# A running sum moved from VectorE to TensorE and ScalarE, and broadcast constants read from PSUM

**Profiler page.** One profiled execution on the slowest core, in us unless ns is written; L12 is line 12 of the kernel. 1 busy time (PEld: TensorE's weight loads), 2 busy tenths in 40 slices (PEclk: granted clock), 3 DMA queues, 4 the chain that ended last, 5 costly groups with the idle time before them and its releaser, 6 DMA issues. The chain is left out here.

```text
span 7043.9 us, 110103 instructions
## 1 busy us (share of the span) xinstructions
PE 5450.6 (77%) x21867; PEld 3056.4 (43%) x21868; DVE 4771.9 (68%) x10130; ACT 1761.9 (25%) x4758; POOL 3336.0 (47%) x3240
## 2 busy tenths in 40 slices
PE   1667658999999999999995488888756567676665
PEld 0212123444444444444442466666433355555564
DVE  5999976888888888878875266777721235555554
ACT  0000002222222222222221000000101147777772
POOL 1000006555555555555552377777100057777771
PEclk9555559999999999999997577777877768889986
DMA  2222228888888888888882244444166633333330
GB/s 66 97 96 96 96 85 180 185 183 183 182 183 182 185 184 183 183 183 183 184 184 60 56 102 98 101 101 101 47 229 229 229 85 91 87 90 87 89 90 14
DMA packets 769771, 928.19 MB, mean 132 GB/s; under 512 B 220176, under 2 KB 514861, under 8 KB 769354
## 3 DMA queue, kind: packets, MB, share of 16 engines
q1 hardware_dynamic: 665764, 736.38, 39.9%
q0 software_dynamic: 103856, 190.18, 12.4%
HBM read 754.70 MB, written 171.39 MB: 131 GB/s over the span
## 5 line engine op out<-in xcount | busy, mean ns | idle before, releaser
L626 POOL DMA_INDIRECT gx<-tab_dup,idx x784 | 834.5, 1064 | 1170.4 <-DMA idx<-in_idx 931.8
L1655 POOL DMA_INDIRECT gx<-tab_q,idx x784 | 912.8, 1164 | 959.0 <-DMA idx<-in_idx 723.7
L633 POOL DMA_INDIRECT gq<-tab_q,idx x784 | 741.1, 945 | 855.1 <-PE bank L658 674.6
L667 PE MATMUL bank<-z,cv 128*128 128x512 f32 (+1 forms) x1960 | 957.4, 602 | 0.0
L981 POOL DMA_INDIRECT gx<-tab,idx x784 | 750.2, 957 | 407.8 <-issue 232.3
L667 PE MATMUL bank<-z,ck 128*128 128x512 f32 (+1 forms) x1960 | 931.7, 612 | 0.0
L1353 PE MATMUL bank<-adj_hot,adj_lo_hot 128*128 128x400 f16 x1568 | 574.3, 519 | 260.9 <-DVE adj_hot L1333 260.9
L1673 PE MATMUL bank<-vw,oe 128*128 (+1 forms) x1640 | 440.6, 356 | 354.6 <-issue 219.6
L767 DVE TENSOR_TENSOR z<-bank,sh 128x2560 f32<-128x2560 f32 x196 | 553.7, 2825 | 195.1 <-PE bank L650 195.1
L1027 PE MATMUL bank<-msg,oh 128*96 128x260 f32 x1824 | 622.6, 501 | 46.3 <-DVE msg L1191 45.4
L667 PEld LDWEIGHTS bank<-z,ck 128*128 128x128 f32 (+1 forms) x1960 | 339.5, 188 | 578.4 <-issue 578.4
(11 more groups left out here) (387 smaller groups left out, 9279.3 us busy)
## 6 DMA issues: line engine op xcount, KB each, us to landing
sh<-in_sh SPq DMA_DIRECT2D x196, 640.0 KB
ablk<-adj SPq DMA_DIRECT2D x36, 3200.0 KB, 19.1
sh<-in_sh SPq DMA_DIRECT2D x196, 512.0 KB
adj<-adj_acc SPq DMA_DIRECT2D x392, 200.0 KB, 1.9
dT<-dloc_row SPq DMA_DIRECT2D x401, 192.0 KB
rows<-o SPq DMA_DIRECT2D x196, 272.0 KB, 3.8
rst<-reset_add SPq DMA_DIRECT2D x196, 256.0 KB, 3.3
rows<-gx SPq DMA_DIRECT2D x196, 136.0 KB, 3.0
```

Of the source, the lines that this page charges most:

```text
L626: nc.gpsimd.indirect_dma_start(out=gx[:, par, j, :], out_offset=None, in_=tab_dup, in_offset=bass.IndirectOffsetOnAxis(ap=idx[:, r, j:j + ...
L633: nc.gpsimd.indirect_dma_start(out=gq[:, par, j, :], out_offset=None, in_=tab_q, in_offset=bass.IndirectOffsetOnAxis(ap=idx[:, r, CH + j:C ...
L667: mm = nc.tensor.matmul(bankx[:], coef[r, j, :], z[r, par, j, :], start=(j == first), stop=(j == last))
L1655: nc.gpsimd.indirect_dma_start(out=gx[:, q, c, :], out_offset=None, in_=tab_q, in_offset=bass.IndirectOffsetOnAxis(ap=index, axis=0)).then ...
```

**Starting point.**

| what | value |
|---|---|
| median of three runs | 7049.02 us (7038.74 to 7051.17) |
| profiled execution | 7045.71 us, span 7043.9 us |
| busy over the span | PE 77%, DVE 68%, POOL 47%, PEld 43%, ACT 25% |
| 155 to 1000 us (adjacency) | 845.00 us: PE 575.13, PEld 166.22, DVE 838.94, ACT 2.58, POOL 0.00 busy; granted clock 0.53, 95 GB/s |
| 6000 to 6500 us (in the last edge stage) | 500.00 us: PE 347.05, DVE 282.85, ACT 358.99, POOL 397.42 busy; granted clock 0.90 |
| ScalarE's 128 x 512 f32 copy out of PSUM, L1699 | 593 ns mean |

**Task.**

```
def _L2(x, edge_index, ...):              # three rounds
    agg = segment_sum(h[src], dst)        # done as h times a dense adjacency count matrix
    z = (1 + eps[l]) * h + agg
    z = relu(relu(z @ W1[l].T) @ W2[l].T)
    h = batch_norm(z)

def _L3(x, edge_index, edge_attr, ...):
    msg = concat([x[src], x[dst], edge_attr])        # per edge
    m = msg @ W1 + b1
    m = silu((m - mean(m)) * rsqrt(var(m) + eps) * gamma + beta)
    m = m @ W2 + b2
    agg = segment_sum(m, dst)
    return x + mlp(concat([x, agg]))
```

**Change tried.** In `build_adjacency` the sum of a step no longer runs on VectorE. A fifth product, the f32 identity times the `acc` buffer of the step before, is added into the same PSUM bank after the four f16 products, and ScalarE copies the bank to `acc`. Where a new group begins, the product takes a fifth `acc` buffer that holds zeros; its number comes from a table `slot_i` that VectorE makes once, and TensorE's sequencer loads one entry per step. In `layer3_edges`, gamma, beta and the first 96 columns of `ramp_f` are copied once into PSUM bank 4, and three VectorE operations read them there.

```diff
@@ -1227,7 +1227,10 @@
                 base = sb(ctx, "adj_base", [P, P], F16)
                 lo_hot = sb(ctx, "adj_lo_hot", [P, RING, CH, P], F16)
                 hot = sb(ctx, "adj_hot", [P, RING, CH, GW], F16)
-                acc = sb(ctx, "adj_acc", [P, RING, GW])
+                acc = sb(ctx, "adj_acc", [P, RING + 1, GW])
+                turn_i = sb(ctx, "adj_turn_i", [1, VB * P], I32)
+                slot_f = sb(ctx, "adj_slot_f", [1, VB * P])
+                slot_i = sb(ctx, "adj_slot_i", [1, VB * P], I32)
                 iota, rows_in, keys_ok, turned, emptied, diag_ok, spread_ps = (S(n) for n in (
                     "iota_ready", "rows_read", "edge_ok", "turned", "emptied", "tmp_ok", "xT"))
                 load_all([(prev[:], a["dst_prev"].partition_broadcast(P))])
@@ -1237,6 +1240,7 @@
                         nc.gpsimd.iota(tcount[:], pattern=[[1, T]], base=0, channel_multiplier=0).then_inc(iota.h, 1)
                         nc.gpsimd.iota(vcol[:], pattern=[[P, VB]], base=0, channel_multiplier=1).then_inc(iota.h, 1)
                         nc.gpsimd.iota(ramp_i[:], pattern=[[1, GW]], base=1, channel_multiplier=0).then_inc(iota.h, 1)
+                        nc.gpsimd.iota(turn_i[:], pattern=[[1, VB * P]], base=RING - 1, channel_multiplier=0).then_inc(iota.h, 1)
                         pool.wait_ge(keys_ok.h, keys_ok.at(1))
                         for k in range(VB):
                             nc.gpsimd.indirect_dma_start(
@@ -1247,7 +1251,7 @@
                     @block.vector
                     def _(dve):
                         chain(dve, nc.vector.memset(ones[:], 1.0))
-                        dve.wait_ge(iota.h, iota.at(3))
+                        dve.wait_ge(iota.h, iota.at(4))
                         chain(dve, nc.vector.tensor_copy(ramp[:], ramp_i[:]))
                         chain(dve, nc.vector.tensor_scalar(base[:], ramp[:, 0:P], -1.0, None, ALU.add))
                         chain(dve, nc.vector.tensor_scalar(prev[:], prev[:], 4, None, ALU.arith_shift_right))
@@ -1309,7 +1313,7 @@
                         for n in range(2 * CH):
                             act.wait_ge(turned.h, turned.at(n + 1))
                             nc.scalar.activation(key[:, n // CH, n % CH, :], bank[n % 2][:, 0:VB * P], ACT.Copy).then_inc(emptied.h, 1)
-                iota.passed(3)
+                iota.passed(4)
                 keys_ok.passed(2)
                 rows_in.passed(16 * VB)
                 diag_ok.passed(VB)
@@ -1319,10 +1323,15 @@
 
                 hot_ok, acc_ps, acc_ok = S("hid_ok"), S("k_ps"), S("kw_ok")
                 put = [S(f"adj_put{r}") for r in range(RING)]
+                slot_ok = S("adj_slot_ok")
                 with nc.Block() as block:
                     @block.vector
                     def _(dve):
-                        chain(dve, nc.vector.memset(acc[:, RING - 1, :], 0.0))
+                        chain(dve, nc.vector.tensor_scalar(turn_i[:], turn_i[:], RING - 1, None, ALU.bitwise_and))
+                        chain(dve, nc.vector.tensor_scalar(slot_f[:], turn_i[:], float(-RING), None, ALU.add))
+                        chain(dve, nc.vector.tensor_tensor(slot_f[:], slot_f[:], same[0:1, :], ALU.mult))
+                        chain(dve, nc.vector.tensor_scalar(slot_i[:], slot_f[:], float(RING), None, ALU.add))
+                        nc.vector.memset(acc[:], 0.0).then_inc(slot_ok.h, 1)
 
                         def body(v, r, i):
                             if known_lt(v, VIS):
@@ -1332,16 +1341,7 @@
                                     nc.vector.tensor_scalar(lo_hot[:, r, j, :], base[:], key[:, 1, j, bass.ds(v, 1)], None, ALU.is_equal)
                                     ins = nc.vector.tensor_scalar(hot[:, r, j, :], ramp[:], key[:, 0, j, bass.ds(v, 1)], None, ALU.is_equal)
                                 ins.then_inc(hot_ok.h, 1)
-                            if known_ge(v, 1):
-                                b, c = (r - 1) % RING, (r - 2) % RING
-                                dve.wait_ge(acc_ps.h, acc_ps.at(v))
-                                if known_ge(v, RING + 1):
-                                    dve.wait_ge(put[b].h, put[b].at((i if r else i - 1) * 16))
-                                if known_ge(v, 2):
-                                    dve.wait_ge(acc_ok.h, acc_ok.at(v - 1))
-                                nc.vector.scalar_tensor_tensor(out=acc[:, b, :], in0=acc[:, c, :], scalar=same[:, bass.ds(v - 1, 1)],
-                                                               in1=bank[b][:, 0:GW], op0=ALU.mult, op1=ALU.add).then_inc(acc_ok.h, 1)
-                        run_ring(dve, body, VIS, after=1)
+                        run_ring(dve, body, VIS)
 
                     @block.tensor
                     def _(pe):
@@ -1350,9 +1350,23 @@
                             if known_ge(v, RING):
                                 pe.wait_ge(acc_ok.h, acc_ok.at(v - (RING - 1)))
                             for j in range(CH):
-                                mm = nc.tensor.matmul(bank[r][:, 0:GW], lo_hot[:, r, j, :], hot[:, r, j, :], start=(j == 0), stop=(j == CH - 1))
-                            mm.then_inc(acc_ps.h, 1)
+                                nc.tensor.matmul(bank[r][:, 0:GW], lo_hot[:, r, j, :], hot[:, r, j, :], start=(j == 0), stop=False)
+                            slot = nc.tensor.value_load(slot_i[0:1, bass.ds(v, 1)], min_val=0, max_val=RING)
+                            if known_ge(v, 1):
+                                pe.wait_ge(acc_ok.h, acc_ok.at(v))
+                            nc.tensor.matmul(bank[r][:, 0:GW], ident[:], acc[:, bass.ds(slot, 1), :].rearrange("p o w -> p (o w)"),
+                                             start=False, stop=True).then_inc(acc_ps.h, 1)
+                        pe.wait_ge(slot_ok.h, slot_ok.at(1))
                         run_ring(pe, body, VIS)
+
+                    @block.scalar
+                    def _(act):
+                        def body(v, r, i):
+                            act.wait_ge(acc_ps.h, acc_ps.at(v + 1))
+                            if known_ge(v, RING):
+                                act.wait_ge(put[r].h, put[r].at(i * 16))
+                            nc.scalar.activation(acc[:, r, :], bank[r][:, 0:GW], ACT.Copy).then_inc(acc_ok.h, 1)
+                        run_ring(act, body, VIS)
 
                     @block.sync
                     def _(sp):
@@ -1597,7 +1611,9 @@
                         chain(dve, nc.vector.tensor_scalar(cut[PT:P, :], cut[PT:P, :], 1.0 / HID, None, ALU.mult))
                         chain(dve, nc.vector.tensor_scalar(vw[PT:P, :, :], vw[PT:P, :, :], cut[PT:P, :], None, ALU.subtract))
                         chain(dve, nc.vector.memset(agg[:], 0.0))
-                bH, bA = bank[0:2], bank[2:4]
+                        chain(dve, nc.vector.tensor_copy(bank[4][:, 0:2 * HID], gbe[:].rearrange("p k w -> p (k w)")))
+                        chain(dve, nc.vector.tensor_copy(bank[4][:, 2 * HID:2 * HID + PT], ramp_f[:, 0:PT]))
+                bH, bA, bC = bank[0:2], bank[2:4], bank[4]
                 idx_in, ea_in, dT_in, gathered = ([S(f"{n}{j}") for j in range(4)] for n in (
                     "idx_in", "feat_in", "sh_in", "gathered"))
                 oht_ok, oh_ok, h_ps, hs_ok, sq_ok, var_ok, dev_ok, rstd_ok, nrm_ok, lin_ok, bias_ok, si_ok, a_ps, acc_ok = (S(n) for n in (
@@ -1744,19 +1760,19 @@
                                 dve.wait_ge(nrm_ok.h, nrm_ok.at(t - 5))
                                 if known_ge(t, 10):
                                     dve.wait_ge(si_ok.h, si_ok.at(t - 9))
-                                nc.vector.tensor_tensor(lin[:, q, :, :], nrm[:, q, :, :], gbe[:, 0, :].unsqueeze(1).to_broadcast([P, CH, HID]),
+                                nc.vector.tensor_tensor(lin[:, q, :, :], nrm[:, q, :, :], bC[:, 0:HID].unsqueeze(1).to_broadcast([P, CH, HID]),
                                                         ALU.mult).then_inc(lin_ok.h, 1)
                             if known_ge(t, 7) and known_lt(t, TE + 7):
                                 q = (r - 7) % 4
                                 if known_ge(t, 11):
                                     dve.wait_ge(a_ps.h, a_ps.at(t - 10))
                                 cols = slice((t - 7) * CH, (t - 6) * CH) if isinstance(t, int) else bass.ds((t - 7) * CH, CH)
-                                nc.vector.tensor_tensor(oh[:, q, :, :], ramp_f[:, 0:PT].unsqueeze(1).to_broadcast([P, CH, PT]),
+                                nc.vector.tensor_tensor(oh[:, q, :, :], bC[:, 2 * HID:2 * HID + PT].unsqueeze(1).to_broadcast([P, CH, PT]),
                                                         dloc[:, cols].unsqueeze(2).to_broadcast([P, CH, PT]), ALU.is_equal).then_inc(oh_ok.h, 1)
                             if known_ge(t, 6) and known_lt(t, TE + 6):
                                 q = (r - 6) % 4
                                 dve.wait_ge(lin_ok.h, lin_ok.at(t - 5))
```

(2 more changed lines are left out.)

**Outcome.** Run time went down by 4.1%.

The changed kernel takes 6760.92 us (median of 4 runs, 6759.11 to 6763.97) beside 7047.58 us before: ratio 0.9592, 95% interval 0.9578 to 0.9605. The spans of the two profiled executions, 6762.2 and 7043.9 us, differ by 281.7 us.

What follows compares the result with a forecast made beforehand. VectorE was taken to bound the adjacency stage before and after, and to be nearly saturated in the last edge stage. 7049 - 187 (adjacency) + 5 (setup) - 20 (last edge stage) gave about 6847 us, range 6800 to 6970 us.

Steps and rivals of the forecast that it cites:

- the adjacency term: Adjacency stage: taking the carry off VectorE brings a step from about 2.13 to 1.65 us, 187 us saved.
- the term for the last edge stage: Last edge stage: gathers may no longer be stretched, but VectorE is nearly saturated, so only 20 us of gain.
- The reason given for 1.65 instead of 1.57 us: Adjacency stage: VectorE stays the limit at 1.57 us per step, and some stretches at cold TensorE clock raise it to 1.65.
- the 0.34 us of the sum: Adjacency stage: time forecast for the 400-column f32 product on TensorE at full clock, 0.67 us at half.
- The 5 us for setup: Longer memset and slot arithmetic for the adjacency stage: 5 us of added cost.
- The feared slower case: Adjacency stage: half clock plus exposed slot load on TensorE, 2.65 us per step, about 7240 us; chance of slower 0.07.

**Why the prediction was wrong: GpSimd's gathers, not VectorE, held the last edge stage.**

The kernel was forecast to fall from 7049 to 6847 us, and it fell to 6761 us. The direction and the adjacency term held. The step that failed is the term for the last edge stage: 20 us were forecast, 114 us were measured. It took VectorE for nearly saturated there, so that shorter gathers would free little; the stage was paced by GpSimd's gathers.

**Main cause, first part (about 170 of 282 us between the two profiled executions): VectorE was rid of the carry, the running sum, in the adjacency stage.** The forecast said that a step of that stage would take about 1.65 instead of 2.13 us, 187 us saved in 392 steps. Measured were 2.124 us before, (991.1 - 160.6) / 391, and 1.669 us after, (817.7 - 165.0) / 391, so 178 us. That term was right, and its cause is shown: with an f32 product of zeros added on TensorE and the carry left on VectorE the granted clock rose from 0.53 to 1.00, the step stayed at 2.125 us and the kernel took 7051.5 us, beside 7055.4 us of the kernel before. The rise of the clock alone gave nothing.

**The reason given for 1.65 instead of 1.57 us was wrong, and that the number came out near was luck.** Stretches at half clock were expected; the granted clock was 0.99 over the stage. The copy was expected to overlap the f16 products; it does, but the next identity product waits for it. What holds the step up is this serial chain: identity product 0.93 us, ScalarE's copy 0.50 us, and 0.19 us in two handovers, and every fourth step, at the turn of the loop, is 0.2 us longer, for a reason that was not looked for. With the carry cut out of the chain (the product reads zeros and waits for no copy) the step fell to 1.58 us on average and the kernel by another 34 us.

**The f32 product was taken for half its size.** A 512-column f32 product was read as 0.43 us from the distance of two weight loads, but each f32 product has two records: 784 for 392 steps. In the changed kernel 0.77 us lie between the start of the identity product and that of the f16 products behind it, against the 0.34 us of the sum. TensorE's need at full clock was therefore about 1.35 us by the records (two of 0.34 us and four of 0.17 us from start to start) and not 1.0 us, and at half clock about 2.7 us and not 2.0 us, an estimate. It cost the forecast nothing only because 1.35 us is still under VectorE's 1.58 us.

**The 5 us for setup were about right.** The first copy comes 4.4 us later than the first sum did (165.0 instead of 160.6 us); 1.3 us of it are the larger memset (1.73 instead of 0.39 us). Another 6 us between the adjacency stage and the last edge stage can be spread between executions.

**Main cause, second part (114 of 282 us): in the last edge stage the gathers no longer wait for VectorE.** The forecast saw that a gather took 2.47 instead of 0.94 us when it met VectorE's operations, and set that aside because VectorE seemed nearly saturated, through 0.65 us of pause ahead of each of its four sums per step. The mistake was to take the engine's waits for its own need. The pause stands ahead of three of the four sums only, and with it VectorE's own ordered work is about 5.1 to 5.2 us per step: from 6311.48 to 6316.58 us one step took 5.10 us.

```profile
6311.48 0.48 DVE L1735 TENSOR_SCALAR oe<-dT,row_f 96x512 f32<-96x512 f32 x1
6311.87 0.68 DVE L1747 TENSOR_TENSOR lin<-nrm,gbe 128x512 f32<-128x512 f32 x1
6312.47 0.55 DVE L1754 TENSOR_TENSOR oh<-ramp_f,dloc 128x384 f32<-128x384 f32 x1
6312.94 0.68 DVE L1759 TENSOR_TENSOR lin<-lin,gbe 128x512 f32<-128x512 f32 x1
6313.58 0.28 DVE L1767 TENSOR_TENSOR gw<-gw,bank 96x128 f32 x1
...
6316.58 0.61 DVE L1735 TENSOR_SCALAR oe<-dT,row_f 96x512 f32<-96x512 f32 x1
```

The stage took 5.75 us per step on average, and 5.9 us in the middle. The missing 0.6 to 0.8 us showed in part as VectorE's wait for ScalarE's square root (37.3 us in 20 waits, 6000 to 6500 us) and TensorE's for the gathers (27.2 us in 13 waits): VectorE was held in some steps and not in others. GpSimd, in contrast, waited for hardly anything but its own 0.30 us between gathers. In 6000 to 6500 us it was busy for 397.9 us and spent 96.3 us on that issue time, with 1181 ns for a gather. The gathers of these 500 us before and after, and the two waits before:

```profile
L1655 POOL DMA_INDIRECT gx<-tab_q,idx x337 | 397.9, 1181 | 102.7 <-issue 96.3 <-PE bank L1674 5.2 <-DMA idx<-in_idx 1.2
...
L1671 POOL DMA_INDIRECT gx<-tab_q,idx x369 | 348.8, 945 | 151.4 <-issue 115.2 <-PE bank L1690 36.2
...
DVE rstd L1741 <- ACT dev L1694: 37.3, 20, 2.6
PE bank L1673 <- DMA gx<-tab_q,idx: 27.2, 13, 3.2
```

Four gathers of 1.18 + 0.30 us are 5.9 us, the step. After the change four of 0.945 + 0.30 us are 5.0 us, GpSimd waits 36.2 us for TensorE, VectorE's wait for the square root is down to 10.1 us, and VectorE's 5.2 us set the step.

The runs show it from both sides. With the three operands in PSUM and nothing else changed the kernel took 6938.0 us, 108 us less than before, and VectorE's sums of the stage spanned 1065.4 us. With the operands in SBUF and two instead of four gathers per step they spanned 1065.0 us, nearly the 1061.8 us of the changed kernel (1176.4 before), although half of the gathers stayed stretched (1605 ns on average). VectorE's operations themselves did not become cheaper: 678 ns before and 676 ns after for the product with gamma (medians). The higher granted clock of the stage (0.98 instead of 0.90) did not come from the adjacency half: with that half alone, 6898.6 us, the clock of the stage was 0.86 to 0.89 and the sums spanned 1213.6 us. The clock rose to 0.98 in the run with two gathers as well, with the operands in SBUF. How much of the 114 us is TensorE's shorter products, once the gathers come in time, was not separated.

**What stretches a gather.** Most gathers that begin while VectorE runs back-to-back operations with two inputs in SBUF are held until the run has ended, and then take nearly their usual time: the gather that began at 6311.98 us took 2.47 us and ended 0.87 us after 6313.58 us, when the sum behind the run began. Of the 820 gathers of the stage before the change 194 began within such a run of three operations: 132 ended about 0.82 us after the last operation's end, 43 were let go after the first or second operation, and 19 were not held. It goes with two inputs, and not with SBUF alone: the comparison ahead of the run (`oe`, one tensor as its input) still had its operands in SBUF after the change, and the 21 gathers that began during it from 6000 to 6500 us took 976 ns on average, at most 1065 ns. With only the row of column numbers (the ramp) in PSUM, an input of the middle one of the three operations, the run is broken: the kernel took 6946.5 us, 109 us less than the kernel before in the run beside it (7055.4 us), and the stage's sums spanned 1073.4 us, only 8 us more than with all three.
**The feared slower case did not come.** It was 2.65 us per step, from half clock and an exposed load of the slot number on TensorE's sequencer. The clock was 0.99, and the identity product began 0.15 us after the copy that it waits for, so no 0.65 us for the load of the slot number appear ahead of it.

**What to carry to other kernels.**

Before an engine is called saturated, compare its own ordered work in one undisturbed step with the mean step; waits that come only in some steps are slack and not work. An engine that issues gathers is the limit when its busy time and its issue time add up to the stretch, and then it pays to see which VectorE operations stretch the gathers: one operand of one operation in the middle of a run gave all but 8 us here. When a running sum moves to TensorE, count the loop of product, copy and product; it ran at 1.62 us here, just above the 1.58 us of the engine that was relieved. And count the records of a product before its time is read from the distance of two.

**What the hardware showed that was not expected.**

- TensorE's granted clock was 0.53 through the adjacency stage with four f16 products a step (137.9 us busy in 200 us), and 1.00 with one f32 product more at the same step time (143.1 us busy in 200 us). Nearly equal busy time went with two different clock levels, 1.2 and 2.4 GHz. What makes the difference was not tried.
- At full clock (granted 1.00) a 400-column f32 product is two records whose starts lie 0.34 us apart where nothing holds them, and an f16 product of the same shape is one, 0.17 us from start to start.
- What VectorE does as a gather begins mostly decides: of the 103 gathers that began ahead of a run of the three operations and ran into it, in the kernel before, 90 took their usual time (up to 1.01 us). But six that began 0.06 to 0.24 us ahead of it were held until its end; they are the longest of all, 2.63 to 2.81 us.
- Between two operations of such a run a gather is sometimes let go and mostly not (43 against 132 of those that began within it). What decides was not found.
- The same instructions in the last edge stage took 1213.6 us with the adjacency half of the change alone, where the stage began 167 us earlier, and 1176.4 us in the kernel before (1175.1 us with the product of zeros added). That is 3% of the stage, in single profiled executions, of which the first was the longest of four. That the moments at which gathers and VectorE meet differ is seen (163 instead of 138 gathers held to the end of a run); what shifts them is not shown.
